# Clearing banks first, sooner copies and loads, and row variance on GpSimd in a four-layer graph kernel

### What is the reference?

```python
x = _layernorm(x + _L0_gnn_ref(x, adj, L0_gnn_W, L0_gnn_a), axis=-1)   # attention, 8 heads
x = _layernorm(x + _L1_gnn_ref(x, adj, L1_gnn_W, L1_gnn_a), axis=-1)   # attention, 1 head, ELU
x = _layernorm(x + _L2_gnn_ref(x, nodemask, adj, ...), axis=-1)        # relational, gated, ReLU
x = _layernorm(x + _L3_gnn_ref(x, adj, ...), axis=-1)                  # attention, 4 heads

def _layernorm(x, axis=-1, eps=1e-05):
    m = jnp.mean(x, axis=axis, keepdims=True)
    v = jnp.var(x, axis=axis, keepdims=True)
    return (x - m) / jnp.sqrt(v + eps)
```

### What was edited?

1. The banks O and WE are cleared by VectorE before its work on the constants, not after it. In the first steps ScalarE copies the second half of the score rows one copy sooner, TensorE scores before the second transpose and projects rows 2 later, and VectorE takes the second weights before `top_lanes(2)`.
2. The variance of portion 0 after the first and the second layer moves from VectorE to GpSimd (`variance_pool`, new, eight operations for seven). After the second layer the Newton step moves from VectorE to GpSimd as well. The roots come one step later.
3. At the end of the second layer ScalarE does the second half of normalizing slabs 1 and 2 and the load of the activation table in other places.
4. In the relational layer adj is loaded three steps ahead, not two.

```diff
+    def variance_pool(self, pool, portion):
+        nc, c = self.nc, self.columns(portion)
+        me, ve, mo, vo = (self.stats[:, c, n] for n in (1, 2, 4, 5))
+        mean, d, v = self.mean[:, c], self.d[:, c], self.v[:, c]
+        nc.gpsimd.tensor_tensor(mean, me, mo, ALU.add).then_inc(self.link, 1)
+        nc.gpsimd.tensor_tensor(d, me, mo, ALU.subtract).then_inc(self.link, 1)
+        nc.gpsimd.tensor_tensor(v, ve, vo, ALU.add).then_inc(self.link, 1)
+        pool.wait_ge(self.link, 8 * portion + 3)
+        nc.gpsimd.tensor_scalar(mean, mean, 0.5, None, ALU.mult)
+        nc.gpsimd.tensor_tensor(d, d, d, ALU.mult).then_inc(self.negate, 1)
+        pool.wait_ge(self.negate, 1)
+        nc.gpsimd.tensor_scalar(d, d, 0.25, None, ALU.mult).then_inc(self.link, 1)
+        nc.gpsimd.tensor_scalar(v, v, 1.0 / D, EPS, ALU.mult, ALU.add).then_inc(self.link, 1)
+        pool.wait_ge(self.link, 8 * portion + 5)
+        nc.gpsimd.tensor_tensor(v, v, d, ALU.add).then_inc(self.var, 1)
...
 multi, gpsimd step:
+            if known(t) and t == T - 3:
+                pool.wait_ge(s["stats"], T - 5)
+                after.variance_pool(pool, 0)
+            if known(t) and t == T - 2:
+                after.refine_pool(pool, 0)
             if known(t) and t >= T - 2:
                 later.normalize_pool(t - T + 2, t - T + 2)
...
-            if known(t) and t == T - 3:
-                after.refine_pool(pool, 0)
...
 multi, scalar:
         evac_rows(0, 0, 0)
+        evac_rows(0, 1, 0)
         copy_we(2, 0, 2)
-        evac_rows(0, 1, 0)
...
-            if known(t) and t == T - 4:
+            if known(t) and t == T - 3:
                 after.roots(act, 0)
...
 multi, vector (clear() is called before const.dve):
+    def clear():
+        nc.vector.memset(O[:, :], 0.0)
+        nc.vector.memset(WE[:, :], 0.0)
+        nc.vector.memset(shares[:, 0:1], -0.8)
+        nc.vector.memset(shares[:, 1:2], -0.2).then_inc(s["set"], 1)
...
         weights(0, 0, 0, 0)
+        weights(0, 1, 0, 0)
         top_lanes(2, 2)
-        weights(0, 1, 0, 0)
...
-            if known(t) and t == T - 4:
-                dve.wait_ge(s["stats"], T - 5)
-                after.variance(dve, 0)
...
 multi, tensor:
         tiles(0, 0, 0)
+        scores(0, 0, 0)
+        tiles(0, 1, 0)
         hidden(2, 0, 2, 0, True)
-        tiles(0, 1, 0)
-        scores(0, 0, 0)
...
 single, gpsimd step:
+            if known(t) and t == T - 4:
+                pool.wait_ge(s["stats"], T - 6)
+                after.variance_pool(pool, 0)
+            if known(t) and t == T - 3:
+                after.refine_pool(pool, 0)
...
 single, scalar step:
+            if known(t) and t == T - 3:
+                after.roots(act, 0)
+            if known(t) and t == T - 1:
+                later.normalize_half(2, 2)
             if not known(t) or t + 4 < T:
                 normalize(t + 4, (slot + 4) % R8)
...
+            if known(t) and t == T - 2:
+                const.sizes(act)
+                later.evac_xt(0, 0)
+                nc.scalar.preload_act_table_set("exp_and_others")
             divide(t, slot)
...
-            if known(t) and t == T - 4:
-                after.roots(act, 0)
             if known(t) and t == T - 3:
                 const.lengths(act)
                 later.normalize_half(0, 0)
-            if known(t) and t == T - 2:
-                const.sizes(act)
-                later.evac_xt(0, 0)
                 later.normalize_half(1, 1)
-                nc.scalar.preload_act_table_set("exp_and_others")
             if known(t) and t == T - 1:
                 later.evac_xt(1, 1)
                 later.tanh(0, 0)
-                later.normalize_half(2, 2)
...
 single, vector step:
-            if known(t) and t == T - 4:
-                dve.wait_ge(s["stats"], T - 6)
-                after.variance(dve, 0)
-            if known(t) and t == T - 3:
-                after.refine(dve, 0)
...
 relational, gpsimd:
-            if not known(t) or t + 2 < T:
-                load_adj(t + 2, (slot + 2) % R8)
+            if not known(t) or t + 3 < T:
+                load_adj(t + 3, (slot + 3) % R8)
             if known(t) and t == 0:
                 before.power(pool, 1)
...
             load_adj(1, 1)
+            load_adj(2, 2)
             layer1.tail()
```

More of the change, by code:

```diff
@@ L133, in refine_pool @@
         nc.gpsimd.tensor_tensor(r, r, d, ALU.mult).then_inc(self.negate, 1)
-        pool.wait_ge(self.negate, 1)
+        pool.wait_ge(self.negate, 2)
         nc.gpsimd.tensor_tensor(d, mean, r, ALU.mult).then_inc(self.negate, 1)
-        pool.wait_ge(self.negate, 2)
+        pool.wait_ge(self.negate, 3)
         nc.gpsimd.tensor_scalar(self.nmr[:, c], d, -1.0, None, ALU.mult).then_inc(self.done, 1)
@@ L601, in _ @@
         evac_turned(T - 1, (T - 1) % RING, 1)
+    def clear():
[3 more added lines that the diff above has]
+        nc.vector.memset(shares[:, 1:2], -0.2).then_inc(s["set"], 1)
+    block.clear = clear
     @block.vector
@@ L635, in statistics @@
             ins.then_inc(s["stats"], 1)
[L637 to L640, removed]
         top_lanes(0, 0)
@@ L2187, in _ @@
             rest1, rest2, rest3 = l1.dve(dve), l2.dve(dve), l3.dve(dve)
+            l0.clear()
             const.dve(dve)
```

### What did one profiled run look like?

One profiled execution on the slowest core, in us unless ns is written; L12 is line 12 of the kernel. 1 busy time (PEld: TensorE's weight loads), 2 busy tenths in 40 slices (PEclk: granted clock), 3 DMA queues, 4 the chain that ended last, 5 costly groups with the idle time before them and its releaser, 6 DMA issues.

```text
span 742.2 us, 26151 instructions
## 1 busy us (share of the span) xinstructions
PE 687.0 (93%) x8452; PEld 514.2 (69%) x8484; DVE 613.2 (83%) x1782; ACT 553.6 (75%) x1266; POOL 418.4 (56%) x651
## 2 busy tenths in 40 slices
PE   5999999999989899998689999899999999999793
PEld 4677777777756677776478999766666666676562
DVE  2799989989998899999768888877778777778875
ACT  3677777777756799998568999777777777777572
POOL 4677787788776577776251112355464645555431
PEclk9999999999998999999789999999999999999996
DMA  7344344344330123221014333312212222222211
GB/s 222 116 116 112 114 127 113 104 122 124 90 112 5 45 74 84 71 75 53 0 49 122 87 86 72 65 15 46 63 42 49 57 49 57 49 57 44 50 37 51
DMA packets 34909, 56.17 MB, mean 76 GB/s; under 512 B 4388, under 2 KB 10280, under 8 KB 34856
## 3 DMA queue, kind: packets, MB, share of 16 engines
q1 hardware_dynamic: 25208, 42.75, 19.1%
q0 software_dynamic: 9360, 12.62, 9.3%
q10 hardware_dynamic: 288, 0.13, 0.1%
HBM read 51.32 MB, written 8.39 MB: 80 GB/s over the span
## 4 chain that ended last, share of the span: by engine, by line
PE 82%; DVE 8%; issue 5%; ACT 3%; POOL 1%; DMA 1%; DVEq 0%; SPq 0%; ACTq 0%; POOLq 0%
PE banks L746 10%; PE banks L1363 6%; PE banks L733 6%; PE banks L702 5%; PE banks L754 5%; PE banks L1706 5%; PE banks L1724 4%; PE banks L1732 4%; PE banks L1715 4%; PE banks L1690 4%; PE banks L1680 4%; PE banks L1685 4%; PE banks L1131 3%; PE banks L723 3%; PE banks L1119 3%
## 5 line engine op out<-in xcount | busy, mean ns | idle before, releaser
L621 DVE SCALAR_TENSOR_TENSOR pp<-banks,floor,adj 128x1024 f32<-128x1024 f32 x128 | 159.4, 1266 | 5.5 <-PE banks L733 4.5
L1460 POOL TENSOR_TENSOR pp<-pp,adj 128x512 f32<-128x512 f32 x64 | 72.6, 1148 | 129.1 <-ACT pp L1503 129.1
L1503 ACT ACTIVATE pp<-banks,nobound 128x512 f32<-128x512 f32 x128 | 81.4, 695 | 31.1 <-PE banks L1706 31.1
L746 PE MATMUL banks<-pp,yv 128*17 128x128 f32 x2048 | 82.5, 280 | 0.2
L529 ACT COPY rows<-banks 128x640 bf16<-128x640 bf16 x64 | 44.3, 692 | 41.1 <-PE banks L723 40.9
L1363 PE MATMUL banks<-w2b,xt 128*128 128x256 f32 x256 | 63.7, 394 | 4.2 <-ACT xt L1231 4.2
L746 PEld LDWEIGHTS banks<-pp,yv 128*17 128x17 f32 x2048 | 45.5, 97 | 15.0 <-issue 1.5
L733 PE MATMUL banks<-rows 32*128 32x128 bf16 x1024 | 51.4, 221 | 4.1 <-DVE pp L621 4.1
L1363 PEld LDWEIGHTS banks<-w2b,xt 128*128 128x128 f32 x256 | 48.2, 199 | 10.1 <-issue 4.4
L452 POOL TENSOR_TENSOR oo<-turned,rall 128x512 f32<-128x512 f32 x32 | 33.8, 1057 | 35.5 <-DVE rall L627 35.5
L869 POOL TENSOR_TENSOR yres<-oo,x 128x512 f32 (+1 forms) x32 | 40.7, 1270 | 21.7 <-DVE oo L1041 21.7
(11 more groups left out here) (217 smaller groups left out, 1959.9 us busy)
## 6 DMA issues: line engine op xcount, KB each, us to landing
adj<-in_adjt SPq DMA_DIRECT2D x64, 256.0 KB, 2.7
xt<-in_xt SPq DMA_DIRECT2D x32, 256.0 KB, 2.8
x<-in_x SPq DMA_DIRECT2D x32, 256.0 KB, 2.7
adj<-in_adj POOLq DMA_DIRECT2D x32, 256.0 KB, 3.0
out_ngd<-yres SPq DMA_DIRECT2D x32, 256.0 KB, 2.1
adj<-in_adjt POOLq DMA_DIRECT2D x32, 128.0 KB, 3.0
ident<-in_ident ACTq DMA_DIRECT2D x1, 64.0 KB, 2.3
w0t<-in_w0t SPq DMA_DIRECT2D x1, 64.0 KB, 2.1
```

The lines of the kernel that those rows point to most:

```text
L621: nc.vector.scalar_tensor_tensor(pp[:, g], S[g % 2][:, :].rearrange("p (h n) -> p h n", n=N), floor[:, slot:slot + 1], adj[:, slot, g:g + ...
L746: ins = nc.tensor.matmul(O[32 * h:32 * h + w, c:c + N], yv[:, slot % 2, g * H + 4 * half + h, :], pp[:, g, 4 * half + h, :], start=True, s ...
L1460: nc.gpsimd.tensor_tensor(pp[:, slot % 2, h], pp[:, slot % 2, h], adj[:, slot], ALU.mult).then_inc(s["pm"], 1)
L1503: nc.scalar.activation(pp[:, slot % 2, h], S[h][:, :], ACT.Exp, bias=k["nobound"][:, :], scale=SCALE).then_inc(s["p"], 1)
```

### What were the times without the change?

| what | value |
|---|---|
| time, median of 3 | 744.84 us |
| profiled execution, its own time | 746.21 us |
| its span | 742.2 us |
| busy share of PE, DVE, ACT, POOL | 93%, 83%, 75%, 56% |
| chain that ended last: PE, DVE, issue, ACT, POOL | 82%, 8%, 5%, 3%, 1% |
| PE, DVE, ACT, POOL busy in 185 to 200 us (15 us) | 15.00, 13.71, 11.09, 12.25 us |
| PE busy in 215 to 230 us, mean granted clock | 11.45 of 15 us, 0.66 |
| PE busy in 350 to 355 us, mean granted clock | 3.18 of 5 us, 0.74 |
| PE busy in 365 to 370 us, mean granted clock | 2.67 of 5 us, 0.61 |
| PE busy in 375 to 380 us, mean granted clock | 3.76 of 5 us, 0.66 |

### What happened to the run time?

The edit saved 1.1% of the run time.

The changed kernel takes 739.01 us (median of 6, 733.9 to 739.98) where the kernel before takes 745.78 us (median of 6): the ratio is 0.9894, 95% interval 0.9860 to 0.9928, so it is faster by 1.1%. That ratio is one of means and stands for 7.9 us; the two medians lie 6.8 us apart. The profiled execution took 738.26 us, its span is 734.1 us.

A forecast was written before the change was run, and what follows sets the result against it. TensorE, busy in 93% of the span, was taken to bound the kernel; gains of 1.0, 4.3 and 5.3 us sum to 10.6, taken as 8.8 for later waits, giving 736.0 us, range 731.0 to 741.0.

The forecast's parts named there:

- the first layer's variance: End of the attention layer: without VectorE's variance, TensorE's 3.55 us wait and slow stretch nearly vanish; gain 4.3 us.
- the sooner loads: Into the relational layer: the gather waits 0.67 us for a slab whose load stood behind the power; 0.6 us taken.
- the start: First projection waits 1.54 us for VectorE's clearing of banks; clearing first and the new order give 1.0 us in all.
- the second layer's Newton step: Into the relational layer: VectorE loses 2 us to variance, waits 1.92, spends 1.2 on Newton; 2.5 us taken.
- ScalarE's order: Into the relational layer: table load of 1.28 us and two normalizations stand before the last ELU; 2.2 us taken.
- The step that the first projection would start some 1.2 us sooner: Start: with banks cleared first, the small-weights product and copy to w0e gate the first projection instead: about 1.2 us.
- The step that the rest of the kernel would follow: Start: the sooner first projection was counted as kernel time, within 1.0 us for all the start changes.
- the join: Into the relational layer: GpSimd's slower Newton step holds the joins of ScalarE and VectorE at step 29; 2.5 us taken.
- 1.8 for waits that stay: TensorE's later waits, on joins that stay, give some back: the 10.6 us sum was taken as 8.8.

### Why was the prediction right?

The prediction was 736.0 us, with a range of 731.0 to 741.0; measured were 739.0 us, 7.9 us less than before by the ratio of means, where 8.8 were forecast. The direction and the sum held. Of the parts, the first layer's variance and the sooner loads held about as forecast; the start and the second layer's Newton step did not, and ScalarE's order gained more, for another reason. That the total held is in part luck.

The parts are read from stretches: the same operation is looked up in the traces of two kernels, and the difference of its start is followed from one such operation to the next. The stretches used here end near the end of the first layer, in step 27 of the second, and at the ninth tanh of the relational layer. Executions of one program differ by 1 us and more in such a stretch, as the clock falls behind the same wait in one and not in the other.

**The main cause.** Two parts of the change carry the gain, both by taking work out of the way of TensorE where it idled and then ran at its lower clock. The larger one is ScalarE's order at the end of the second layer, which copies xt and normalizes for the relational layer sooner: with that order alone put back the kernel took 744.75 us, ratio 0.9978, and the stretch from step 27 of the second layer to the ninth tanh gained 1.8 us and not 6.4. The other is the first layer's variance, now off VectorE: with it put back, TensorE again waited 3.56 us, and the stretch from the end of the first layer into the second gained 0.9 us and not 4.8. GpSimd's work in the second layer takes 2.6 us of that back, and the start gave nothing that can be told from zero: alone it gave a ratio of 1.0019, a loss of 1.4 us with an interval from a gain of 0.1 to a loss of 3.0.

**The start: 1.0 us of gain was forecast, none came.** The step that the first projection would start some 1.2 us sooner held (0.87 us; the load of xt bounds it now). The step that the rest of the kernel would follow failed. TensorE's matmuls begin at the long duration and change to the short one at some moment, and starting sooner did not bring that moment forward: the first group of lasting short duration stood at 18.1 us in the kernel before and at 18.8 us at the earliest in those with both changes of the start. In five profiled kernels with the same program up to 200 us it came at about 19 us twice, at 24 us once and at 30 us twice, and step 29 of the first layer was 0.1 us sooner to 4.4 us later than in the kernel before. The start changes alone gave 748.56 us against 746.37 (medians), ratio 1.0019 (0.9998 to 1.0040). Whether the new order makes the late moment more frequent stays open. The Trainium skill, "TensorE: Matmul & The Clock Gate", in its part on the clock gate, says that the point of transition varies from run to run with when the first matmuls fall. These traces agree that it varies, but by 11 us (19 to 30 us), where the page gives half a microsecond to either side for matmuls back to back; here there are waits between the first groups.

**The first layer's variance: 4.3 us were forecast, about 3.5 came.** Five profiled kernels with it on GpSimd gained 3.5 to 4.8 us in the stretch, 4.3 on average; the three with it on VectorE gained 0 to 1.4, 0.8 on average. The wait of 3.55 us is gone, and the lower clock behind it in three of the five (a mean of 1.00 from 215 to 240 us, 0.93 in the other two, against 0.80, 0.86 and 0.93 without the move), and GpSimd was late by 0.32 and 1.05 us where 0.5 and 1.4 were forecast; its eight operations took 3.8 us, not 3.5. This step was right, for the reason that was given.

**The second layer's variance and Newton step: 2.5 us of gain were forecast, a loss of 2.6 us came.** This is the step that failed. It counted what VectorE would be spared and took a little off for the join. But both VectorE and ScalarE need the constants of the Newton step before they can go on, so it is the time from the last statistics to the last constant that counts, and that grew: the variance took 4.15 us on GpSimd (352.61 to 356.76) and 1.97 us on VectorE (349.31 to 351.28), the Newton step 2.74 and 1.17 us. VectorE finished its weights 5 us sooner and then waited 4.84 us for GpSimd, and meanwhile TensorE's clock fell to 0.50. With both put back on VectorE the stretch gained 9.0 us and not 6.4, with no fall of the clock from 350 to 385 us, and the kernel took 737.35 us; against the other executions with the work on GpSimd the loss is 2.1 to 3.2 us. The Trainium skill, "GPSIMD Engine Reference", section "Engine selection", gives two-input elementwise operations as about half as fast on GpSimd. The trace comes near it: the two steps took 2.1 and 2.3 times as long, but with eight operations for seven and six for four; for each operation that is 1.8 and 1.6 times, and a single 128x104 multiply took 0.41 us against 0.27.

**ScalarE's order: 2.2 us were forecast, 4.6 came, for another reason.** The forecast priced the table load of 1.28 us and two normalizations ahead of the last ELU. The load is worth nothing there: put back alone, it left the stretch at 6.5 us gained. Two things were not priced. The larger is the first copy of xt, which now comes ahead of the division of step 30. With the order put back it stands behind that division, for which ScalarE waits 2.93 us; TensorE then waits 4.13 us for the copy and not 1.34, and its first projection for the relational layer starts 2.8 us later. The other is the normalization of slab 2, which stood behind the first tanh: in the kernel before, TensorE waited 2.90 us for it and then ran two groups slowly, 3.19 us for a projection that takes 1.89 (377.09 and 371.68 us in the two timelines). The remaining 1.8 us arise behind that first projection, with this wait in them. This split is read from the traces; no run put one of the two back alone.

**The sooner loads: 0.6 us were forecast.** The wait of 0.67 us is gone, and from the fifth to the ninth tanh all kernels with the sooner loads gained 0.85 us, while the kernel with the start changes alone, which has the old loads, gained nothing there (-0.1 us). No run put the loads alone back, and with the Newton step back on VectorE, where the layer is ready sooner, the first gather waited 0.72 us for its load even so.

**The sum.** The parts do not simply add, since ScalarE's order and GpSimd's step meet in one join: with the order and the loads but without GpSimd's step the stretch gained 9.0 us, with GpSimd's step and the loads but the old order 1.8, with all three 6.4, and with none 0.1. So the sum is the start (-1.4), the first layer's variance (3.5) and that whole stretch less the 0.1 (6.3): 8.4 us against 7.9 measured, but each term is known to 1 us or so only, so that it comes this close says little. The forecast reached much the same with 1.0, 4.3 and 5.3, less 1.8 for waits that stay. The 1.8 had no working behind it; it happened to cover the start, and the order's larger worth covered the Newton step. That is luck. The last 1.4 us of the profiled execution's gain come in the last layer, where nothing was changed: TensorE waits the same 3.55 us there in both kernels, but its clock fell behind that wait in the kernel before (a mean of 0.93 from 685 to 710 us) and not in this execution (1.00). Other profiled kernels have -1.4 to +2.6 us there, so it is no effect of the change.

### What carries over to other kernels?

Work moved to a slower engine to free a busy one pays where its result is wanted much later, as in the first layer, and costs where the freed engine itself waits for the result a step on; add up the time from the last input to the last consumer, not the busy time saved. Near the end of a stage, look for the small operation that stands behind one that waits (here a copy of xt behind a division that waits for VectorE, and a normalization behind a tanh) before counting the expensive one: they held TensorE, and its lower clock afterwards added to the price. And where executions spread by several microseconds, cut two traces at the same operations and compare stretch by stretch, with more than one trace where it can be had; a median over ten runs could not see an effect of some 4 us that the stretch showed, while single stretches differed by 1 us or more through the clock alone.

### What did the runs show of the hardware that was not expected?

- With one and the same program up to 200 us, TensorE's matmuls went from the long to the short duration (1.05 to 0.63 us for a group of 16, 128x128) for good at about 19, 24 or 30 us. Step 29 of the first layer came up to 4.4 us later with it.
- In two of these executions the clock rose at about 9 us, fell back at 12 us and rose again at 29.5 and 18.9 us. The same group took the short duration at the first place and the long one at the second (ScalarE's order put back):

```profile
9.27 0.76 PE L723 MATMUL banks<-w0e,xt 128*128 128x144 f32 x4
...
19.38 1.33 PE L723 MATMUL banks<-w0e,xt 128*128 128x144 f32 x4
```

- The granted clock was reported as 1.00 from 20 to 30 us in executions where the matmuls took the long and the short duration alike (103 and 183 of them in 9.66 us busy). Where the trace holds an earlier change of the clock, as in the execution just shown, the column is right: 0.53 for 111 matmuls in 9.66 us.
- Behind one and the same wait of 3.55 us in the last layer, the next group of eight matmuls took the long duration (2.08 us) in five of the eight profiled executions and the short one (1.16 us) in three. Whether the clock falls behind such a wait differs from one execution to the next.
- A table load of 1.28 us right ahead of the last ELU cost nothing: with it there or moved ahead, the stretch gained 6.5 and 6.4 us, because TensorE waited 1.69 and 1.70 us for the same later copy of ScalarE in both.
